# Summing all eight quads of a block on VectorE, with a ring of eight quads, in a gather-and-sum kernel

### What is the reference?

```python
# xv (2048, 32) f32, xi (2048, 32) int, emb (32, 1250, 496) f32
gathered = table[idx] for each field          # (2048, 32, 496)
e = gathered * xv[:, :, None]
s = jnp.sum(e, axis=1)
qi = 0.5 * (s * s - jnp.sum(e * e, axis=1))   # (2048, 496)
h = jax.nn.relu(xv @ W1 + b1)                 # (2048, 1024)
y = jnp.concatenate([qi, h], axis=1) @ W2 + b2
```

### What does the change do?

All eight quads of a block, but for quads 4 to 7 of the last, are scaled by ACT and added by VectorE (seven additions in a block where there were five). TensorE's operands for quads 2 and 6, and the five instructions that built them with others, shrink to one. The ring holds eight quads instead of six. ACT squares only pairs of quads, after each odd quad; `square_sums` moves from quad 1 to quad 5 of the next block, and VectorE's `weigh_sums` from quad 3 to quad 6 (the last but one behind the loop). The pieces of `weigh_half` come one quad later. VectorE's product with the hidden layer (L484) moves from quad 0 to quad 7, in the last block to quad 4.

```diff
...
-    slots = 6
+    slots = 8
...
-    end_quads = (2, 4, 5, 6, 7)
-    block_quads = (2, 6)
-    wide = [s for s in range(quads) if s not in block_quads]
+    end_quads = (4, 5, 6, 7)
+    wide = [0, 1, 2, 3, 4, 5, 6, 7]
...
-        return n % quads in (end_quads if n // quads == end else block_quads)
...
+        return n // quads == end and n % quads in end_quads
...
                         pool.wait_ge(squared, squared_with(n - slots))
-                        if by_tensor(n - slots):
-                            pool.wait_ge(rows_summed, tensor_before(n - slots + 1))
-                        else:
-                            pool.wait_ge(added, adds_with(n - slots))
+                        pool.wait_ge(added, adds_with(n - slots))
...
                 if s == 4 and i == end:
-                    square_scaled(n - 1, 1)
+                    square_scaled(n - 2, 2)
...
-                    if s == 3 or s == 7:
-                        square_scaled(n - 3, 2)
-                    elif s == 5 or (s == 1 and i > 0):
-                        square_scaled(n - 2, 1)
-                if s == 1 and i > 0:
+                if s % 2 == 1 and n > 2 and not by_tensor(n):
+                    square_scaled(n - 3, 2)
+                if s == 5 and i > 0:
                     square_sums(i - 1)
...
-                                            added_up[:, i % 2, j, :], start=False, stop=(i < end),
+                                            added_up[:, i % 2, j, :], start=True, stop=(i < end),
...
                 if i > 0:
 
                     pe.wait_ge(sum_squared_ready, i)
-                sum_quad(i * quads + 2)
+
+                pe.wait_ge(added, adds_with(i * quads + (3 if i == end else 7)))
+                last = sum_fields(i)
                 if i < end:
-                    sum_quad(i * quads + 6)
-                    pe.wait_ge(added, (i + 1) * adds)
-                    sum_fields(i).then_inc(summed, 1)
-            pe.wait_ge(added, adds_with(end * quads + 3))
-            sum_fields(end)
+                    last.then_inc(summed, 1)
             pe.wait_ge(hidden_used, blocks)
...
-            for n in range(all_quads - deep + 1):
+            for n in range(all_quads - deep + 2):
                 i, s = n // quads, n % quads
                 if s > 0 and not by_tensor(n):
                     add_quad(n)
-                h, j = divmod(n - deep - 1, deep)
+                h, j = divmod(n - deep - 2, deep)
                 if h >= 0:
                     if j == 0:
                         dve.wait_ge(squared, max(squared_with(h * deep + k) for k in range(deep)))
                     weigh_half(h, j)
-                if s == 0:
+
+                if s == 6 and i > 0:
+                    weigh_sums(i - 1)
+                if s == 7 or n == end * quads + 4:
...
-                if s == 3 and i > 0:
-                    weigh_sums(i - 1)
...
             for j in range(GROUPS):
                 weigh_half(2 * end, j)
 
+            weigh_sums(end - 1)
...
```

More of the change, by code:

```diff
@@ L37, in fm_kernel @@
     end = blocks - 1
-    end_quads = (2, 4, 5, 6, 7)
-    block_quads = (2, 6)
-    wide = [s for s in range(quads) if s not in block_quads]
+    end_quads = (4, 5, 6, 7)
+    wide = [0, 1, 2, 3, 4, 5, 6, 7]
     adds = len(wide) - 1
     def by_tensor(n):
-        return n % quads in (end_quads if n // quads == end else block_quads)
-    def tensor_before(n):
-        return n // quads * len(block_quads) + sum(s < n % quads for s in block_quads)
+        return n // quads == end and n % quads in end_quads
     def wide_with(n):
@@ L58, in last_add @@
     def last_add(n):
-        return n % quads == (3 if n // quads == end else quads - 1)
-    square_of = {2: 1, 0: 2, 1: 2, 3: 3, 6: 4, 4: 5, 5: 5, 7: 6}
-    end_square_of = {2: 1, 0: 2, 1: 2, 3: 3, 4: 4, 5: 5, 6: 6}
+        return n % quads == (3 if n // quads == end else 7)
+    square_of = {0: 1, 1: 1, 2: 2, 3: 2, 4: 3, 5: 3, 6: 4, 7: 4}
+    end_square_of = {0: 1, 1: 1, 2: 2, 3: 2, 4: 3, 5: 4, 6: 5}
     def squared_with(n):
         i, s = divmod(n, quads)
-        return i * 6 + (end_square_of if i == end else square_of)[s]
+        return i * 4 + (end_square_of if i == end else square_of)[s]
     lines = blocks * GROUPS
     assert per * quads == fields and gathers == blocks * in_block and dim <= 512
-    assert wide == [0, 1, 3, 4, 5, 7] and quads == 8
+    assert quads == 8
     assert lines <= P and halves == 2 and deep == 4 and slots % 2 == 0 and deep % 2 == 0
@@ L95, in fm_kernel @@
         own_group = sb("own_group", [P, GROUPS])
-        weights = sb("weights", [P, blocks, len(block_quads), GROUPS, COLS])
         end_weights = sb("end_weights", [P, deep, GROUPS, COLS])
@@ L105, in fm_kernel @@
         added_up = sb("added_up", [P, 2, GROUPS, dim])
-        weights_sum = sb("weights_sum", [P, GROUPS + 1])
+        weights_sum = sb("weights_sum", [P, 1])
         weighted = sb("weighted", [P, dim])
@@ L149, in fm_kernel @@
         weights_ready = sem("weights_ready")
-        rows_summed = sem("rows_summed")
         fetched = [sem(f"fetched{s}") for s in range(slots)]
@@ L292, in sum_rows @@
             def sum_rows(n, j):
[L293 to L300, removed]
+                s = n % quads
+                return nc.tensor.matmul(sum_ps[j * COLS:(j + 1) * COLS, 0:dim], end_weights[:, s - deep, j],
+                                        gathered[:, n % slots, j], start=False,
+                                        stop=(s == quads - 1), tile_position=(0, j * COLS))
             def sum_quad(n):
@@ L305, in sum_quad @@
                     last = sum_rows(n, j)
-                last.then_inc(rows_summed, 1)
+                return last
             def sum_fields(i):
@@ L327, in _ @@
             pe.wait_ge(own_sample_ready, 1)
-            pe.wait_ge(weights_ready, GROUPS + 1)
+            pe.wait_ge(weights_ready, 1)
             for i in range(blocks):
@@ L450, in spread @@
                     accum_out=weights_sum[:, unread:unread + 1]).then_inc(weights_ready, 1)
[L452 to L456, removed]
             spread(end_weights[:].rearrange("p s j c -> p (s j) c"), values[:, gathers - deep * GROUPS:],
-                   deep * GROUPS, GROUPS)
+                   deep * GROUPS, 0)
             dve.wait_ge(w1_loaded, 48)
```

### What does the profiler show before the change?

The page is one execution under the profiler, slowest core; times in us unless marked ns, Lnnn a source line. Parts: engine busy times, 40 slices in busy tenths (PEclk is TensorE's granted clock), DMA queues, the critical chain, the costliest instruction groups (busy, mean ns, idle before and its releaser), DMA issues.

```text
span 678.0 us, 2912 instructions
## 1 busy us (share of the span) xinstructions
PE 158.5 (23%) x502; PEld 31.4 (5%) x502; DVE 479.5 (71%) x431; ACT 485.7 (72%) x591; POOL 510.7 (75%) x524
## 2 busy tenths in 40 slices
PE   0314041140311413123130321404114041140335
PEld 0000000000000000000000000000000000000001
DVE  6358676787667786686867858767678676777678
ACT  2577777777777687676876867867777777768776
POOL 6777777777777777777777777777777777777773
PEclk9999999999999999999999999999999999999997
DMA  7676776767767777676777767777676776767774
GB/s 226 183 203 180 203 205 180 202 194 203 204 178 204 193 202 201 181 203 180 204 205 191 204 180 203 198 200 203 179 203 180 205 203 193 203 180 202 206 193 124
DMA packets 33685, 131.95 MB, mean 195 GB/s; under 512 B 8641, under 2 KB 8769, under 8 KB 33634
## 3 DMA queue, kind: packets, MB, share of 16 engines
q0 software_dynamic: 32768, 130.06, 69.4%
q1 hardware_dynamic: 800, 1.31, 0.6%
q10 hardware_dynamic: 98, 0.40, 0.2%
HBM read 131.72 MB, written 0.01 MB: 194 GB/s over the span
## 4 chain that ended last, share of the span: by engine, by line
POOL 53%; issue 24%; ACT 9%; DMA 8%; DVE 6%; PE 0%; POOLq 0%; DVEq 0%
POOL gathered L215 53%; DMA gathered<-emb,index_rows 8%; ACT squares L243 4%; ACT gathered L231 3%; DVE running_ps L424 3%; DVE squares L408 2%; ACT squares L237 2%; DMA index_raw<-index 0%; DVE added_up L424 0%; DVE weighted L394 0%; DVE weighted_late L504 0%; PE hidden_ps L358 0%; POOLq L211 0%; DVE y L521 0%; DVE late_line L507 0%
## 5 line engine op out<-in xcount | busy, mean ns | idle before, releaser
L215 POOL DMA_INDIRECT gathered<-emb,index_rows x512 | 509.2, 994 | 157.4 <-issue 148.0
L231 ACT ACTIVATE gathered<-gathered,values 128x496 f32<-128x496 f32 x372 | 232.5, 695 | 153.9 <-DMA gathered<-emb,index_rows 153.9
L408 DVE SCALAR_TENSOR_TENSOR squares<-squares,w_ps 128x1984 f32<-128x1984 f32 (+1 forms) x128 | 273.4, 2166 | 0.0
L424 DVE SCALAR_TENSOR_TENSOR running_ps<-gathered,running_ps 128x1984 f32<-128x1984 f32 x45 | 100.3, 2228 | 96.3 <-ACT gathered L231 96.3
L237 ACT ACTIVATE squares<-gathered 128x3968 f32<-128x3968 f32 (+1 forms) x62 | 165.3, 2667 | 0.0
L298 PE MATMUL sum_ps<-gathered,weights 128*32 128x496 f32 x248 | 58.3, 1033 | 366.6 <-DMA gathered<-emb,index_rows 366.6
L243 ACT ACTIVATE squares<-gathered,values 128x496 f32<-128x496 f32 x140 | 87.7, 697 | 22.1 <-DMA gathered<-emb,index_rows 19.7
L424 DVE SCALAR_TENSOR_TENSOR added_up<-gathered,running_ps 128x1984 f32<-128x1984 f32 x16 | 35.5, 2222 | 55.6 <-ACT gathered L231 55.6
L333 PE MATMUL hidden_ps<-w_b,value_rows 33*128 33x512 f32 x64 | 60.4, 1097 | 16.8 <-DVE value_rows L460 16.8
L311 PE MATMUL sum_ps<-added_up,own_sample 128*32 128x496 f32 x128 | 30.1, 1034 | 127.5 <-DVE added_up L424 127.5
L424 DVE SCALAR_TENSOR_TENSOR running_ps<-gathered 128x1984 f32<-128x1984 f32 x16 | 36.0, 2249 | 12.4 <-ACT gathered L231 12.4
(11 more groups left out here) (37 smaller groups left out, 21.1 us busy)
## 6 DMA issues: line engine op xcount, KB each, us to landing
gathered<-emb,index_rows POOLq DMA_INDIRECT x512, 3.6
w_all<-w SPq DMA_DIRECT2D x1, 760.0 KB, 5.9
values<-value SPq DMA_DIRECT2D x1, 256.0 KB, 3.0
value_rows<-value_t ACTq DMA_DIRECT2D x1, 256.0 KB
index_raw<-index SPq DMA_DIRECT2D x1, 240.0 KB, 4.9
w_b<-w ACTq DMA_DIRECT2D x1, 128.0 KB
index_raw<-index SPq DMA_DIRECT2D x1, 16.0 KB, 2.7
w_b<-b ACTq DMA_DIRECT2D x1, 4.0 KB
```

The costliest lines, as they stand in the source:

```text
L215: nc.gpsimd.indirect_dma_start(out=gathered[:, n % slots, j, :], out_offset=None, in_=emb, in_offset=bass.IndirectOffsetOnAxis(ap=index_ro ...
L231: return nc.scalar.mul(rows_of_one, rows_of_one, values[:, g:g + 1])
L408: return nc.vector.scalar_tensor_tensor(of, of, -0.5, w2_ps[:, 0:dim].unsqueeze(1).to_broadcast([P, quads_of.stop - quads_of.start, dim]), ...
L424: nc.vector.scalar_tensor_tensor(added_up[:, i % 2] if last_add(n) else sums, gathered[:, n % slots], 1.0, gathered[:, n % slots - 1] if s ...
```

### How fast was the old version?

| what | value |
|---|---|
| time, median of 3 runs | 678.25 us (677.66 to 678.55) |
| profiled execution: its time, its span | 679.75 us, 678.0 us |
| POOL busy | 510.7 us (75%) |
| ACT busy | 485.7 us (72%) |
| DVE busy | 479.5 us (71%) |
| PE busy | 158.5 us (23%) |
| DMA | 131.95 MB, mean 195 GB/s |
| chain that ended last, by engine | POOL 53%; issue 24%; ACT 9%; DMA 8%; DVE 6% |

### What was expected?

GpSimd was taken to bound the blocks, and the end to decide: seven groups end at about 677.7 us, plus 7.4 us gives 685.1 against a span of 678.0, 7.1 more. Predicted 685.3 us, range 680.5 to 689.5 us.

### Faster or slower?

| | before | after |
|---|---|---|
| time, median of 13 runs each | 678.55 us (674.5 to 683.25) | 686.91 us (683.0 to 690.1) |
| profiled execution: its time, its span | 679.75 us, 678.0 us | 682.55 us, 680.7 us |
| DVE busy | 479.5 us (71%) | 541.3 us (80%) |
| ACT busy | 485.7 us (72%) | 533.4 us (78%) |
| POOL busy | 510.7 us (75%) | 506.5 us (74%) |

The account below looks back on a forecast made before the run.

Parts of the forecast that it names:

- Added work and the wider ring change nothing in the blocks: In the blocks: GpSimd bounds them, so a wider ring buys nothing and two more additions of 2.2 us cost nothing.
- The piece and the hidden product behind the last addition delay ScalarE to 664.4 us: Last block: the half whose place ACT waits for is weighed at about 664.4 us instead of 661.7.
- TensorE's last sums wait for the squared sums, and seven groups follow: Last block: sums squared until 670.0 us, then seven groups, two at 1.65 and five at 0.85 us, until about 677.7.
- The long gathers, those beside an addition of two quads from SBUF, keep about the same loss: Once a block, the gather beside that addition takes 2.92 us instead of 0.95; about the same loss was expected.
- the phase: When the two-quad SBUF addition falls beside gathers; strongest faster case about 11 us less, 674.5 us; chance of faster 0.06.

### Why was the prediction right?

The prediction was 685.3 us, 7.1 us more than before, all of it lost in the last block; the measured loss is 5.3 to 9.4 us. The main cause of the slowdown is the order of work in the last block, and not the added work: ScalarE squares the sums of the block before only after it has squared quads 4 and 5, and TensorE's last sums, ready since 652.5 us, wait for that until 665.61 us. In the changed kernel the stretch from the last gather's start to the end is 16.72 us where it was 9.68 us, and these 7.04 us are within the measured loss. Putting the squared sums back to quad 1 in the last block alone took 3.35 us of it away; also weighing the squares one piece sooner and moving the hidden product forward took 3.11 us more, and left the time at 0.9988 times that of the kernel before (0.9962 to 1.0015) with all eight quads added up and the ring of eight in place. The other way round, squaring the sums late in the last block of the kernel before, and weighing them behind the loop, with nothing else of the change, lengthened the stretch by 4.86 us and the time to 1.0057 times (1.0034 to 1.0081). The late squaring cost 4.86 us alone, and only 3.35 us came back when it was undone in the changed kernel, because VectorE's longer queue then sets the end there.

- *Added work and the wider ring change nothing in the blocks.* Right. GpSimd starts a gather every 1.25 us (0.95 busy, 0.30 issue) in both kernels and, once it has begun, never pauses longer than that; 62 us more of VectorE and 48 us more of ScalarE fill idle time.
- *The piece and the hidden product behind the last addition delay ScalarE to 664.4 us.* The time is right: measured 660.18 us, with a last gather that started 4.34 us sooner, so 664.5 us when the gathers come as in the profile before. The reason given is not quite: the prediction lists the extra addition (2.2 us), the product (1.2 us) and a piece (2.1 us) for a delay of 2.7 us, and they make 5.5 us. The extra addition lies in the 4.32 us that VectorE idled ahead of the last addition (0.80 us idle remain). Behind that addition come a piece of 2.14 us and the product of 1.15 us, and the weighing of the sums (0.59 us) has left that place: 2.70 us.
- *TensorE's last sums wait for the squared sums, and seven groups follow.* Right: `sum_fields` starts at 665.61 us, released by `sum_squared`, the first two groups take 1.65 us each from start to start and the rest mostly 0.83 us, and VectorE's product of the late squares (`weighted_late`) begins 7.8 us later, where the prediction had 7.7 us (670.0 to 677.7 us). From there to the end it took 7.3 us, where 7.4 was reckoned. In the kernel before, `sum_fields` did start right behind the addition, at 656.81 us. The sum was 7.1 us; the traces say 7.04 us.
- *The long gathers, those beside an addition of two quads from SBUF, keep about the same loss.* Loose for one execution: they took 24.84 us over their usual 0.95 in the profile before and 20.45 us in the one after, which hides 4.4 us of the loss there. Over several runs it held about: with no addition reading two quads from SBUF the kernels still differed by 6.04 us, so the long gathers did not make the loss.

One thing was understated: that the phase can move a time "by some us either way" held of each single run, the kernel before too. Its runs spread over 674.5 to 683.25 us, where the first three had spread over 0.9 us. With no addition reading two quads from SBUF, four runs spread over 2.0 us, beside 6.2 us in seven runs of the kernel before on the same chip; so few runs can only suggest the cause.

### What carries over to other kernels?

Added work that fits into an engine's idle time in the steady blocks still has to be followed through the last block, where a piece that moves behind the last addition lengthens the time, unless another engine's wait hides it. Look above all at a small operation put late in an in-order engine's queue for the sake of the blocks: if another engine's last work waits for it, everything queued there starts late too. Where single runs scatter, compare the stretch behind the start of the last input in the traces too: here it left out the gathers whose lengths differ from run to run. It was read from one profile of each kernel, so how much it scatters itself is not known.

### What did the runs show of the hardware?

A VectorE addition that reads both quads from SBUF holds up a gather that GpSimd issues beside it: 1.82 to 2.99 us instead of 0.95 in the profiles before and after, once in each of the 16 blocks. The additions of the same size that read one quad from SBUF and the other operand from PSUM (`running_ps`) hold up none; with that form alone all 512 gathers took 946 ns on average and the kernel before fell from 680.44 to 656.44 us. That is a larger cost than all that the change moved. That run leaves quad 0 out of the sums; what it costs to add quad 0 in some other way was not run. The Trainium skill (SBUF — State Buffer, "Who interferes with whom") says that a DVE instruction with two SBUF inputs contends with a GpSimd instruction that reads SBUF; the traces agree, with 2.92 us beside such an addition and 0.95 us beside the others.

Which gather is held turns on hundredths of a microsecond. In the five profiles with such additions, 80 additions in all, a gather that had started up to 0.04 us after the addition still passed in 0.94 or 0.95 us, and the next, 1.25 us behind it, was held; one that started 0.05 us after it or later was held itself, for up to 3.00 us. Every held gather ended 0.80 to 0.83 us behind the addition's end, whenever it had started. The addition can be the one that waits: where the gather that passed had started within 0.02 us ahead of it or up to 0.04 us behind its start, the addition took 2.24 to 2.31 us instead of 2.23. The difference between the two outcomes, about 1.1 us in each of 16 blocks, is large enough for the scatter between runs; that it is all of it was not shown.
